# Selective scan on one core: VectorE evacuates a summed tile behind the scan of a step, not between its product and its scan

## The chip, the cores and the metric

The kernel runs on one core of one Trainium2 chip. The metric is the time of one execution on the device in microseconds (us), taken as the median of three runs. The engines are named as in the profile: PE is TensorE, DVE is VectorE, ACT is ScalarE, POOL is GpSimd, SP is SyncE, which here only issues transfers.

## The reference

The input `x` has 8 images of 96 channels and 48 x 48 pixels (L = 2304 positions). Two blocks follow each other, each with a residual. The first is a state-space block, the second an attention block. What the change touches is the selective scan of the first:

```python
def step(h, xs_t):
    d_t, u_t, B_t, C_t = xs_t
    dA = jnp.exp(d_t[..., None] * A)
    h = h * dA + (d_t * u_t)[..., None] * B_t[:, :, None, :]
    y = jnp.einsum('bkdn,bkn->bkd', h, C_t)
    return (h, y)
...
x_dbl = jnp.einsum('bkdl,kcd->bkcl', xs, x_proj_w)
...
ys = selective_scan(xs, delta, A, Bs_, Cs_, Ds.reshape(K, D_INNER))
ys = ys[:, 0:2] + ys[:, 2:4, :, ::-1]
```

There are K = 4 directions through the image, 192 channels and 16 states per channel. The scan runs along all 2304 positions. The attention block (8 heads of 12 channels over the 2304 positions) is

```python
attn = jax.nn.softmax(jnp.einsum('bhnd,bhmd->bhnm', q, k) * SCALE, axis=-1)
out = jnp.einsum('bhnm,bhmd->bhnd', attn, v)
```

## The kernel before, in words

All eight images ("batches") go through the core one after the other. While batch b is scanned, the attention of batch b-1 is computed between the steps of the scan, so seven scans carry an attention with them; the first carries the convolution front of batch 1 instead, and the last attention runs alone. Between two scans stands a part without steps (layer norm, projections, depthwise convolution).

**Tiles and steps.** A tile is 8 channels x 16 states = 128 rows, so a direction has 24 tiles. A tile is scanned along L in three chunks of 768 positions, and one chunk is one *step*: 72 steps a direction. A direction is written as three *stretches* (q = 0, 1, 2) of 24 steps (t = 0 to 23), eight tiles each. There are 8 x 4 x 3 = 96 stretches and 2304 steps.

**One step t**, engine by engine:

- PE broadcasts the chunk of delta times u into a pair of PSUM banks (`broadcast_u`, L1803 and L1804); two such slots alternate, so it waits until the scan of step t-2 is done (semaphore `h_ready`).
- ACT makes exp(delta A) in a ring of six (L1238).
- DVE multiplies the broadcast chunk by B in PSUM (`mult_b`, L1457, the *product*), then scans (`scan_chunk`, L1478), which waits for the product (`b_ready`), for ACT (`da_ready`), for the scan before (`h_ready`) and for POOL having read the older of two state buffers (`hc_ready`).
- POOL multiplies the scanned states by C (L1016).
- When all three chunks of a tile are there, PE sums the 16 states into one PSUM bank, `BANK_Y` (`sum_tile`, L1816). The four parts of a tile's sum are spread: parts 0 and 1 in the step with t % 3 = 2, parts 2 and 3 in the next one, t % 3 = 0, behind that step's broadcast; a score matmul of the attention stands between two parts. The last part raises `hc_used`. Part 0 of the next tile waits for `y_ev`, since there is one such bank.
- DVE copies the summed tile out of the bank (`y_evacuate`; L1490 copies in directions 0 and 2, L1488 adds in 1 and 3). It waits for `hc_used` and raises `y_ev`. This happens in the steps with t % 3 = 0, for the tile two back. The last two tiles of a direction are evacuated behind its last step.

**Beside the steps** of a stretch, three *jobs* prepare delta and u of the next direction: SP loads `job_d` and `job_u` (L562, L563; `LOAD_JOB = (0, 5, 11)`), PE projects (L1845; `JOB_START = (4, 9, 15)`), ACT and POOL do the softplus and split the product into three parts. In a scan with attention PE also makes scores (L1896) and the products with v (L1828), three score tiles a step, and ACT their exponentials (L1251). Each engine works strictly in the order that is written out in its loop.

SP issues the chunks of delta for the ring in order too, each when a scan is done (L492), and behind the first of them in a stretch the load of job 0.

Of the kernel before, what the change touches and what calls it, by code (L numbers as in the profile page):

```python
# [26 lines left out]
NS = NG // 2  # L27
# [26 lines left out]
STRETCHES = K * NS  # L54
FRONT = K * NS - NS
# [83 lines left out]
def build(nc, NB, a, out):  # L139
    ctx = ExitStack()  # L140
    with ctx:
# [130 lines left out]
        def piece(c):  # L272
            return slice(c * PC, (c + 1) * PC)

        def bank(i, p=128, n=PC):
            return ps[0:p, i, 0:n]
# [101 lines left out]
        def rep_third(j, kk, i):  # L378


            slot = j * (SPT + 1) + (i - kk) % (SPT + 1)
            return rep[:, slot * SC:(slot + 1) * SC]
# [6 lines left out]
        def u_slot(t, lo=0, hi=SC):  # L389
            return flat[:, U0 + t % 2 * 1024 + lo:U0 + t % 2 * 1024 + hi]  # L390
# [31 lines left out]
        def stat_bank(fb):  # L422

            return 1 if isinstance(fb, int) and fb == 1 else 2
# [16 lines left out]
        def apart(engine):  # L441


            engine.sem_inc(passed[engine.engine], 1)
# [933 lines left out]
        def _(dve):  # L1378
# [24 lines left out]
            def front_step(fb, f, t):  # L1403

                if f:
                    return
                if 3 <= t < 6:
                    if t == 3:
                        dve.wait_ge(s["f_loaded"], (fb + 1) * 16)
                        apart(dve)  # L1410
                    for c in (2 * (t - 3), 2 * (t - 3) + 1):
                        dve.bn_stats(f_stats[:, 6 * c:6 * c + 6], xs[:, piece(c)]).then_inc(s["f_stat"], 1)
                if t == 6:
                    dve.wait_ge(s["f_stat"], fb * 7 + 6)
                    apart(dve)
                    dve.bn_aggr(f_mv[:, :], f_stats[:, :]).then_inc(s["f_stat"], 1)
                if t == 10:
                    dve.wait_ge(s["f_mean"], fb + 1)
                    apart(dve)
                    dve.tensor_copy(f_gn[:, 0:1], ps[0:C, stat_bank(fb), 0:1]).then_inc(s["f_dev"], 1)  # L1420
                    dve.wait_ge(s["f_dev"], fb * 3 + 1)
                    apart(dve)
                    dve.tensor_tensor(f_gn[:, 1:2], f_mv[:, 0:1], f_gn[:, 0:1], ALU.subtract)\
                       .then_inc(s["f_dev"], 1)
                    dve.wait_ge(s["f_dev"], fb * 3 + 2)
                    apart(dve)
                    dve.scalar_tensor_tensor(out=f_gn[:, 3:4], in0=f_gn[:, 1:2], scalar=f_gn[:, 1:2],
                                             in1=f_mv[:, 1:2], op0=ALU.mult, op1=ALU.add)\
                       .then_inc(s["f_dev"], 1)
# [21 lines left out]
            def mult_b(kidx, kk, q, t, first):  # L1451

                if first and t < SPT:

                    dve.wait_ge(rep_loaded[0][t], 16 * (kidx + 1))
                dve.wait_ge(s["ubc"], kidx * DSTEPS + q * BODY + (t + 1))
                dve.tensor_tensor(u_slot(t), u_slot(t), rep_third(0, kk, t % SPT), ALU.mult)\  # L1457
                   .then_inc(s["b_ready"], 1)

            def scan_chunk(kidx, kk, q, t, first):  # L1460

                X = kidx * DSTEPS + q * BODY + t
                back = KS_ORDER[kk] >= 2
                dve.wait_ge(s["da_ready"], X + 1)
                if not (first and t < 2):

                    dve.wait_ge(s["hc_ready"], X - 1)
                if not (first and t == 0):
                    dve.wait_ge(s["h_ready"], X)
                dve.wait_ge(s["b_ready"], X + 1)  # L1470
                init = 0.0
                if t % SPT:
                    prev = h_ring[(t + 1) % 2]
                    init = prev[:, 0:1] if back else prev[:, SC - 1:SC]
                o, d0, d1 = h_ring[t % 2], da_ring[t % RD], u_slot(t)
                if back:
                    o, d0, d1 = o[:, ::-1], d0[:, ::-1], d1[:, ::-1]
                dve.tensor_tensor_scan(o, d0, d1, init, ALU.mult, ALU.add).then_inc(s["h_ready"], 1)  # L1478

            def y_evacuate(kidx, q, T, add, parts_of=None):  # L1480

                if parts_of is not None:
                    dve.wait_ge(s["q_stored"], (parts_of + 1) * 48)

                dve.wait_ge(s["hc_used"], kidx * NT + q * (2 * TG) + (T + 1))
                dst = y_acc[:, bass.ds(q * (2 * TG * YP) + T * YP, YP)]
                if add:
                    dve.tensor_tensor(dst, bank(BANK_Y, n=YP), dst, ALU.add).then_inc(s["y_ev"], 1)  # L1488
                else:
                    dve.tensor_copy(dst, bank(BANK_Y, n=YP)).then_inc(s["y_ev"], 1)  # L1490

            def leftover(f, t):

                if t == COPY_O:
                    dve.wait_ge(s["pv_done"], f * MB)
                    dve.tensor_copy(att_o, bank(BANK_PV)).then_inc(s["o_copied"], 1)  # L1496

            def stretch(b, kk, q, first, ab, more, scan=True):
                inside = ab is None
                kidx = b * K + kk if scan else None  # L1500
                att, att_first = ab is not None, first and kk == 0
                for t in range(BODY):
                    if scan:
                        mult_b(kidx, kk, q, t, first)
                        if kk == 2 and first and t == 2 * SPT:

                            dve.wait_ge(s["y_stored"], b * (2 * NS * 256) + NS * 256)
                        if t % SPT == 0 and not (first and t < 2 * SPT):
                            y_evacuate(kidx, q, t // SPT - 2, kk % 2,
                                       ab if kk == 0 and first and t == 2 * SPT else None)  # L1510
                    if att and not att_first:
                        leftover(ab * STRETCHES + kk * NS + q, t)
                    if scan and inside and kk * NS + q < FRONT:
                        front_step(1, kk * NS + q, t)
                    if scan:
                        scan_chunk(kidx, kk, q, t, first)

            def front_norm(fb):

# [18 lines left out]
            def directions(b, ab, more, fb):  # L1538
                for kk in range(K):
                    kidx = b * K + kk  # L1540
                    stretches(dve, lambda q, first: stretch(b, kk, q, first, ab, more))
                    if kk + 1 == K and fb is not None:
                        front_sums(fb)
                    for T in (2 * TG - 2, 2 * TG - 1):
                        y_evacuate(kidx, NS - 1, T, kk % 2)
                if ab is not None:
                    leftover((ab + 1) * STRETCHES, COPY_O)
                if fb is not None:
                    front_step(fb, 0, 10)
# [105 lines left out]
            def attention(ab):  # L1655
                for kk in range(K):
                    stretches(dve, lambda q, first: stretch(None, kk, q, first, ab, False, False))
                leftover((ab + 1) * STRETCHES, COPY_O)
# [495 lines left out]
```

## Time and profile before

| | |
|---|---|
| median of three runs | 10117.13 us (10106.07 to 10135.11) |
| span of the profiled execution | 10102.8 us |
| busy share of the span | PE 78%, DVE 72%, ACT 64%, POOL 60% |
| product L1457 | 2304 instructions, 944 ns each |
| scan L1478 | 2304 instructions, 1752 to 1813 ns each by its buffers |
| evacuation, L1490 and L1488 | 2 x 384 instructions, 299 and 298 ns each |

The span runs from the first to the last instruction of one profiled execution; the median lies 14.3 us above it. A busy time says how long an engine's own instructions took; a timeline shows start, duration and, in brackets, the idle time in front of an instruction and what ended it. The durations of instructions that follow each other on one engine overlap by some hundredths of a microsecond, so what an instruction costs its engine is read from start to start.

### The profile page before, as it was taken

What the parts mean: (1) busy time and instruction counts of PE and PEld (TensorE: products, weight loads), DVE (VectorE), ACT (ScalarE), POOL (GpSimd) and SP (SyncE); (2) the same over time, 40 slices, a digit from 0 to 9 for tenths busy, and PEclk for the clock granted to TensorE, in tenths of its full rate; (3) what the DMA queues carried; (4) which work ended last, traced back from release to release, by engine and by line L of the source; (5) the groups of instructions that cost most, each with busy time, mean ns of one, the idle gap of its engine ahead of it and who ended that gap; (6) DMA issues with size and microseconds to landing.
All of it is one profiled execution on the core that took longest, in us unless ns stands there. A gap on an engine that the chain in (4) does not pass through costs nothing.

```text
span 10102.8 us, 176447 instructions
## 1 busy us (share of the span) xinstructions
PE 7866.5 (78%) x54736; PEld 2569.1 (25%) x54736; DVE 7322.5 (72%) x6576; ACT 6466.3 (64%) x11830; POOL 6076.6 (60%) x4450
## 2 busy tenths in 40 slices
PE   5576668888788887888778887888878884888768
PEld 2122222222222232222322222222222221222212
DVE  1788848886688866888488875888668895889620
ACT  2343348775577746777477764877468783777578
POOL 0677627774477735777267763877448783777310
PEclk7565579897898978998788987988789995989789
DMA  2556525654356625565256552565345652565300
GB/s 62 165 182 196 182 72 185 190 187 126 123 187 186 186 86 165 186 187 175 74 185 191 186 162 87 187 192 181 113 137 187 193 184 79 187 189 181 109 27 20
DMA packets 767149, 1534.77 MB, mean 152 GB/s; under 512 B 85304, under 2 KB 411428, under 8 KB 757232
## 3 DMA queue, kind: packets, MB, share of 16 engines
q1 hardware_dynamic: 761584, 1520.71, 48.2%
q8 instruction: 471, 7.72, 0.3%
q14 instruction: 486, 3.98, 0.1%
q10 hardware_dynamic: 4608, 2.36, 0.1%
HBM read 1270.29 MB, written 252.44 MB: 151 GB/s over the span
## 4 chain that ended last, share of the span: by engine, by line
PE 37%; issue 19%; DVE 14%; ACT 11%; DMA 9%; POOL 5%; SPq 4%; ACTq 1%; DVEq 0%; POOLq 0%
PE ps L1896 7%; DMA job_u<-u_scratch 6%; PE ps L1828 6%; PE ps L1762 5%; PE ps L1816 5%; ACT probs_buf L1251 4%; DVE rings L1478 4%; DVE ps L1457 3%; DVE job_buf L1478 3%; POOL hc_buf L1016 2%; PE ps L1803 2%; PE ps L1845 1%; PE ps L2012 1%; ACT rings L1238 1%; PE ps L2011 1%
## 5 line engine op out<-in xcount | busy, mean ns | idle before, releaser
L1251 ACT ACTIVATE probs_buf<-ps 128x384 f32<-128x384 f32 x6912 | 3151.0, 491 | 1168.1 <-PE ps L1896 1102.9
L1016 POOL TENSOR_TENSOR hc_buf<-rings,rep 128x768 f32<-128x768 f32 x1152 | 2094.0, 1818 | 1220.6 <-DVE rings L1478 794.6
L1896 PE MATMUL ps<-qp_buf,kp_buf 108*128 108x384 bf16 x6912 | 2282.3, 351 | 616.4 <-ACT probs_buf L1251 283.2
L1016 POOL TENSOR_TENSOR hc_buf<-job_buf,rep 128x768 f32<-128x768 f32 x1152 | 2094.8, 1818 | 979.1 <-DVE job_buf L1478 970.1
L1457 DVE TENSOR_TENSOR ps<-ps,rep 128x768 f32<-128x768 f32 x2304 | 2175.9, 944 | 506.6 <-PE ps L1804 383.3
L1828 PE MATMUL ps<-probs_buf,v_buf 128*13 128x384 f32 x13824 | 1571.1, 529 | 75.0 <-DVE att_buf L1496 43.9
L1816 PE MATMUL ps<-hc_buf,sum_states 128*32 128x144 f32 x24576 | 1496.8, 331 | 145.0 <-POOL hc_buf L1016 111.3
L1803 PE MATMUL ps<-st_buf,pick_channel 96*128 96x512 bf16 x2304 | 1005.5, 436 | 588.4 <-DVE rings L1478 231.0
L1478 DVE TENSOR_TENSOR_SCAN job_buf<-rings,ps 128x768 f32<-128x768 f32 x768 | 1368.4, 1782 | 100.5 <-ACT rings L1238 55.2
L1896 PEld LDWEIGHTS ps<-qp_buf,kp_buf 108*128 108x128 bf16 x6912 | 648.5, 97 | 3087.2 <-ACT probs_buf L1251 2132.5
L1238 ACT ACTIVATE st_buf<-st_buf,a_cols 128x768 f32<-128x768 f32 x1152 | 1062.2, 927 | 88.0 <-DMA st_buf<-delta_scratch 87.8
L1238 ACT ACTIVATE rings<-rings,a_cols 128x768 f32<-128x768 f32 x1152 | 1065.9, 927 | 79.8 <-DMA rings<-delta_scratch 79.7
L1816 PEld LDWEIGHTS ps<-hc_buf,sum_states 128*32 128x32 f32 x24576 | 565.7, 118 | 1033.6 <-issue 926.6
L1478 DVE TENSOR_TENSOR_SCAN rings<-st_buf,job_buf,ps 128x768 f32<-128x768 f32 x384 | 696.2, 1813 | 79.8 <-POOL hc_buf L1016 28.5
L1478 DVE TENSOR_TENSOR_SCAN rings<-rings,job_buf,ps 128x768 f32<-128x768 f32 x384 | 696.1, 1813 | 53.4 <-ACT rings L1238 4.0
L1478 DVE TENSOR_TENSOR_SCAN job_buf<-st_buf,rings,ps 128x768 f32<-128x768 f32 x384 | 695.4, 1811 | 43.2 <-POOL hc_buf L1016 2.2
L1804 PE MATMUL ps<-st_buf,pick_channel 96*128 96x256 bf16 x2304 | 701.0, 304 | 0.0
L1478 DVE TENSOR_TENSOR_SCAN rings<-st_buf,ps 128x768 f32<-128x768 f32 x384 | 672.7, 1752 | 34.8 <-ACT st_buf L1238 20.8
L339 POOL TENSOR_TENSOR rep<-rep,job_buf 96x1152 f32<-96x1152 f32 x128 | 333.3, 2623 | 461.4 <-ACT job_buf L323 461.4
L1092 ACT ACTIVATE job_buf<-ps,dt_bias_a 128x384 f32<-128x384 f32 x192 | 111.3, 580 | 554.0 <-PE ps L1845 553.8
L1803 PEld LDWEIGHTS ps<-st_buf,pick_channel 96*128 96x128 bf16 x2304 | 231.9, 101 | 896.3 <-DVE rings L1478 304.2
L1845 PE MATMUL ps<-job_d,dt_proj_a 12*128 12x384 f32 x384 | 212.7, 639 | 243.4 <-DMA job_u<-u_scratch 243.4
(196 smaller groups left out, 7851.1 us busy)
## 6 DMA issues: line engine op xcount, KB each, us to landing
st_buf<-delta_scratch SPq DMA_DIRECT2D x1152, 384.0 KB
rings<-delta_scratch SPq DMA_DIRECT2D x1152, 384.0 KB
part_scratch<-job_buf SPq DMA_DIRECT2D x1152, 72.0 KB, 3.2
st_buf<-part_scratch SPq DMA_DIRECT2D x192, 432.0 KB, 6.9
rep<-xd_scratch SPq DMA_DIRECT2D x192, 384.0 KB
job_u<-u_scratch SPq DMA_DIRECT2D x192, 192.0 KB
delta_scratch<-job_buf SPq DMA_DIRECT2D x192, 192.0 KB, 4.8
qp_buf<-qk_scratch SPq DMA_DIRECT2D x864, 36.0 KB
```

The lines of the kernel that those rows point to most:

```text
L339: pool.tensor_tensor(dst, dst, tmp[i % 3], ALU.add).then_inc(s["tap_added"], 1)
L1016: pool.tensor_tensor(hc[tile % 2][:, chunk(kk, v)], h_ring[t % 2], rep_third(1, kk, v), ALU.mult).then_inc(s["hc_ready"], 1)
L1238: act.activation(da_ring[t % RD], da_ring[t % RD], ACT.Exp, scale=a_cols[:, bass.ds(q * (2 * TG) + (k * NG * TG + t // SPT), 1)])\
L1251: act.activation(probs[(m % 2) * HG + h], bank(slots["score", p]), ACT.Exp, scale=SCALE)\
L1457: dve.tensor_tensor(u_slot(t), u_slot(t), rep_third(0, kk, t % SPT), ALU.mult)\
L1478: dve.tensor_tensor_scan(o, d0, d1, init, ALU.mult, ALU.add).then_inc(s["h_ready"], 1)
L1762: ins = pe.matmul(square(bank(2 + i, p)), conv_w[i][:, tap * p:(tap + 1) * p], window(pads[i][:, :], tap, 8), start=(tap == 0), stop=(tap ...
L1803: pe.matmul(u_slot(t, 0, 512), pick(t), src[:, 0:512], start=True, stop=True)
L1804: pe.matmul(u_slot(t, 512, SC), pick(t), src[:, 512:SC], start=True, stop=True).then_inc(s["ubc"], 1)
L1816: ins = pe.matmul(ps[32 * j:32 * j + 32, BANK_Y, 0:YP], sum_states[:, 32 * i:32 * i + 32], hc[T % 2][:, col:col + YP], start=(i == 0), sto ...
L1828: ins = pe.matmul(ps[32 * h:32 * h + 13, BANK_PV, 0:PC], v_cols[:, m * HEADS + hg * HG + h, :], probs[(m % 2) * HG + h], start=(m == 0), s ...
L1896: pe.matmul(bank(slots["score", p]), k_parts[:, h, m * 128:(m + 1) * 128], q_ring[:, (kk * NS + q) % 2, h, :], start=True, stop=True).then ...
```

## The change

In `stretch` on DVE the evacuation (with the two waits that go with it in single steps) moves from behind the product to behind the scan of the same step. Nothing else is changed: the other engines, the transfers and the buffers stay as they are. The two evacuations at the end of a direction are not in this loop and stay where they were. 22 of 24 tiles of a direction are moved, 704 of 768 in all.

```diff
                 for t in range(BODY):
                     if scan:
                         mult_b(kidx, kk, q, t, first)
-                        if kk == 2 and first and t == 2 * SPT:
-
-                            dve.wait_ge(s["y_stored"], b * (2 * NS * 256) + NS * 256)
-                        if t % SPT == 0 and not (first and t < 2 * SPT):
-                            y_evacuate(kidx, q, t // SPT - 2, kk % 2,
-                                       ab if kk == 0 and first and t == 2 * SPT else None)
                     if att and not att_first:
                         leftover(ab * STRETCHES + kk * NS + q, t)
                     if scan and inside and kk * NS + q < FRONT:
                         front_step(1, kk * NS + q, t)
                     if scan:
                         scan_chunk(kidx, kk, q, t, first)
+                        if kk == 2 and first and t == 2 * SPT:
+
+                            dve.wait_ge(s["y_stored"], b * (2 * NS * 256) + NS * 256)
+                        if t % SPT == 0 and not (first and t < 2 * SPT):
+                            y_evacuate(kidx, q, t // SPT - 2, kk % 2,
+                                       ab if kk == 0 and first and t == 2 * SPT else None)
```

The instructions of DVE at an ordinary tile (steps t = 11 to 13 of a stretch; the scans carry the opcode of a scalar_tensor_tensor in this listing), before:

```order
L1478 SCALAR_TENSOR_TENSOR job_buf<-rings,ps 128x768 [waits h_ready,b_ready,hc_ready,da_ready]
L1457 TENSOR_TENSOR ps<-ps,rep 128x768 [waits ubc]
L1490 COPY y_acc<-ps 128x144 [waits hc_used]
L1478 SCALAR_TENSOR_TENSOR rings<-st_buf,ps 128x768 [waits h_ready,b_ready,hc_ready,da_ready]
L1457 TENSOR_TENSOR ps<-ps,rep 128x768 [waits ubc]
```

and of the change:

```order
L1478 SCALAR_TENSOR_TENSOR job_buf<-rings,ps 128x768 [waits h_ready,b_ready,hc_ready,da_ready]
L1457 TENSOR_TENSOR ps<-ps,rep 128x768 [waits ubc]
L1478 SCALAR_TENSOR_TENSOR rings<-st_buf,ps 128x768 [waits h_ready,b_ready,hc_ready,da_ready]
L1490 COPY y_acc<-ps 128x144 [waits hc_used]
L1457 TENSOR_TENSOR ps<-ps,rep 128x768 [waits ubc]
```

The copy has moved from between a product and its scan to between that scan and the next product. The second place is the first evacuation of a batch's first direction (t = 6, q = 0), which waits once for the stores of q, before:

```order
L1457 TENSOR_TENSOR ps<-ps,rep 128x768 [waits ubc]
L1483 REGISTER_ALU
L1485 ISA [waits q_stored]
L1490 COPY y_acc<-ps 128x144 [waits hc_used]
L1478 SCALAR_TENSOR_TENSOR rings<-st_buf,ps 128x768 [waits h_ready,b_ready,hc_ready,da_ready]
```

and of the change:

```order
L1457 TENSOR_TENSOR ps<-ps,rep 128x768 [waits ubc]
L1478 SCALAR_TENSOR_TENSOR rings<-st_buf,ps 128x768 [waits h_ready,b_ready,hc_ready,da_ready]
L1483 REGISTER_ALU
L1485 ISA [waits q_stored]
L1490 COPY y_acc<-ps 128x144 [waits hc_used]
```

The scan now stands ahead of both waits. On PE, ACT, POOL and SP the order is the same before and after.

## Rows read from the trace of the kernel before

**Rows 1.** The page: its head and the busy times of the engines.
```profile
span 10102.8 us, 176447 instructions
PE 7866.5 (78%) x54736; PEld 2569.1 (25%) x54736; DVE 7322.5 (72%) x6576; ACT 6466.3 (64%) x11830; POOL 6076.6 (60%) x4450
```

**Rows 2.** Timeline of DVE, one stretch with attention, from its step 11.
```profile
3023.44 1.81 DVE L1478 TENSOR_TENSOR_SCAN job_buf<-rings,ps 128x768 f32<-128x768 f32 x1 [0.71 <-ACT rings L1238]
3025.17 0.94 DVE L1457 TENSOR_TENSOR ps<-ps,rep 128x768 f32<-128x768 f32 x1
3026.02 0.30 DVE L1488 TENSOR_TENSOR y_acc<-ps,y_acc 128x144 f32<-128x144 f32 x1
3026.24 1.75 DVE L1478 TENSOR_TENSOR_SCAN rings<-st_buf,ps 128x768 f32<-128x768 f32 x1
3027.92 0.94 DVE L1457 TENSOR_TENSOR ps<-ps,rep 128x768 f32<-128x768 f32 x1
3028.99 1.81 DVE L1478 TENSOR_TENSOR_SCAN job_buf<-st_buf,rings,ps 128x768 f32<-128x768 f32 x1
```

**Rows 3.** Windows scan 11 to 23, 84 attention stretches: length, PE, PEld, DVE, ACT, POOL.
```profile
1604.72:1638.14 33.42, 29.16 (x276) 9.46 (x276) 32.35 (x29) 28.90 (x56) 32.49 (x27) 1.00 0.59 190
...
sum 2842.65, PE 2496.18 PEld 794.86 DVE 2720.17 ACT 2445.55 POOL 2666.20; mean PE 29.72 PEld 9.46 DVE 32.38 ACT 29.11 POOL 31.74
```

**Rows 4.** Windows from product 0 to product 5, 56 stretches (q over 0).
```profile
9402.56:9416.68 14.12, 11.72 (x100) 3.63 (x99) 13.86 (x14) 11.50 (x22) 9.12 (x5) 1.00 0.55 170
sum 931.07, PE 736.63 PEld 208.17 DVE 781.48 ACT 640.12 POOL 633.96; mean PE 13.15 PEld 3.72 DVE 13.95 ACT 11.43 POOL 11.32
```

**Rows 5.** Timeline of DVE, same stretch as rows 2: steps 5, 9 and 10.
```profile
3004.18 0.97 DVE L1457 TENSOR_TENSOR ps<-ps,rep 128x768 f32<-128x768 f32 x1 [3.74 <-PE ps L1804]
...
3017.01 0.31 DVE L1488 TENSOR_TENSOR y_acc<-ps,y_acc 128x144 f32<-128x144 f32 x1 [0.38 <-PE ps L1816]
...
3018.90 0.94 DVE L1457 TENSOR_TENSOR ps<-ps,rep 128x768 f32<-128x768 f32 x1
```

**Rows 6.** Timeline of SP's issues at the start of that stretch.
```profile
2988.57 0.37 SPq L563 DMA_DIRECT2D job_u<-u_scratch  x1
```

**Rows 7.** Windows from product 5 to scan 11, the 84 stretches of rows 3.
```profile
sum 1706.14, PE 1551.54 PEld 475.07 DVE 1464.62 ACT 1416.52 POOL 1173.60; mean PE 18.47 PEld 5.66 DVE 17.44 ACT 16.86 POOL 13.97
```

**Rows 8.** Waits of DVE: who waited for whom, total us, times, longest.
```profile
DVE y_acc L1490 <- PE ps L1816: 157.0, 88, 8.0
DVE y_acc L1488 <- PE ps L1816: 89.8, 77, 4.0
```

**Rows 9.** Timeline of DVE at the end of a direction.
```profile
3133.78 1.81 DVE L1478 TENSOR_TENSOR_SCAN job_buf<-rings,ps 128x768 f32<-128x768 f32 x1
3135.51 0.28 DVE L1488 TENSOR_TENSOR y_acc<-ps,y_acc 128x144 f32<-128x144 f32 x1
3139.73 0.31 DVE L1488 TENSOR_TENSOR y_acc<-ps,y_acc 128x144 f32<-128x144 f32 x1 [3.94 <-PE ps L1816]
```

**Rows 10.** Timeline of DVE, first stretch of batch 2, steps 6 and 7.
```profile
2709.80 0.31 DVE L1490 COPY y_acc<-ps 128x144 f32<-128x144 f32 x1 [7.48 <-PE ps L1816]
...
2711.93 0.97 DVE L1457 TENSOR_TENSOR ps<-ps,rep 128x768 f32<-128x768 f32 x1 [0.16 <-PE ps L1804]
```

**Rows 11.** Timeline of PE in the stretch of rows 2, around the evacuation of step 9.
```profile
3014.59 0.38 PE L1803 MATMUL ps<-st_buf,pick_channel 96*128 96x512 bf16 x1
...
3015.01 0.45 PE L1816 MATMUL ps<-hc_buf,sum_states 128*32 128x144 f32 x8
...
3016.49 0.45 PE L1816 MATMUL ps<-hc_buf,sum_states 128*32 128x144 f32 x8
...
3018.22 0.35 PE L1804 MATMUL ps<-st_buf,pick_channel 96*128 96x256 bf16 x1
```

**Rows 12.** Windows from scan 11 to scan 23, the 12 stretches of batch 0.
```profile
sum 447.38, PE 336.54 PEld 107.20 DVE 393.07 ACT 177.53 POOL 387.00; mean PE 28.05 PEld 8.93 DVE 32.76 ACT 14.79 POOL 32.25
```

**Rows 13.** Waits of POOL from scan 11 to scan 23 of the stretch in rows 2.
```profile
POOL hc_buf L1016 <- DVE rings L1478: 1.0, 2, 0.5
POOL hc_buf L1016 <- DVE job_buf L1478: 1.0, 2, 0.8
```

## The prediction

> **What bounds the kernel now.** I read the page first: no engine is busy over 78% of the span, DVE 72% [rows 1]. That is a mean over stages, so the next view is DVE's timeline inside a stretch. There three parts look different, and the windows views give each part's length over all stretches.
>
> *Part C, scan 11 to scan 23.* DVE runs without a gap [rows 2]. Read from start to start: product to scan 1.07 us (3027.92 to 3028.99), scan to product 1.73 (3023.44 to 3025.17), so an ordinary step takes 2.80. A step with an evacuation: product to copy 0.85, copy to scan 0.22, scan to product 1.68, together 2.75. The point is that the distance from product to scan is 1.07 with the copy and 1.07 without it: the scan needs the product's result, and the copy fills the time in which DVE would wait for that. The copy is free where it stands, or even 0.05 better than free. Twelve steps, four of them with a copy, make 8 x 2.80 + 4 x 2.75 = 33.40, and the window of one stretch reads 33.42 [rows 3]. Over 84 stretches the sum is 2842.65, 33.84 each: only 0.44 above that floor. In part C DVE sets the pace.
>
> *Part A, product 0 to product 5 (q = 1, 2).* The shortest window is 14.12, the mean 931.07 / 56 = 16.63 [rows 4]. The other 2.5 us are a wait at product 5, 3.74 in the stretch shown [rows 5]: PE stands in step 4 before job 0 for its load, issued at 2988.57 [rows 6], right behind the last scan of the stretch before. This runs from that scan to product 5 whatever DVE does between.
>
> *Part B, product 5 to scan 11.* The floor is 4 x 2.80 + 2 x 2.75 + 1.07 = 17.77, the mean 1706.14 / 84 = 20.31 [rows 7]. Here PE and ACT are catching up after the job: the evacuation of step 9 waits 0.38 for PE's sum [rows 5], and scan 11 still waits 0.71 for ACT [rows 2].
>
> **What the change removes.** DVE waited 157.0 + 89.8 = 246.8 us for the sums [rows 8]. Of this the second evacuation at each direction's end, which is not moved, takes about 3.94 [rows 9], times 32 directions = 126. So 121 us belong to the 704 moved ones. Seven of them are the first of a direction 0 with attention, with 7.48 each [rows 10], 52 together. The other 69 lie nearly all at steps 6 and 9, in part B.
>
> Behind the scan, these waits end before DVE arrives. But what is late next is the broadcast of the following step, on the same PE. In the stretch shown the copy of step 9 waits for the sum that starts at 3016.49, and the broadcast of step 10 starts its second half at 3018.22 and takes 0.35, ready at 3018.57 [rows 11]. Product 10 started at 3018.90 [rows 5]: at most 0.33 can be won. In the seven long waits the next product itself waited 0.16 for its broadcast [rows 10]: nothing is won.
>
> **What it adds.** In the new place scan to copy takes 1.73, as at a direction's end (3133.78 to 3135.51) [rows 9]. Copy to product does not occur in the trace. The nearest row is copy to scan, 0.22 [rows 2], and I take it; the upper bound is the copy's own 0.30 plus 0.05 for a product that no longer overlaps, 0.35. Nothing excludes a lower end of 0, if the product overlapped the whole copy; then only the lost 0.05 is paid. A step with an evacuation then takes 1.07 + 1.73 + 0.22 = 3.02 instead of 2.75: **0.27 us a tile** (0.05 to 0.40), 190 us if all 704 were paid in full.
>
> The Trainium skill, page "VectorE: DVE Perf Modes", section "The DRAIN you can't avoid", says that the next Vector op does not start until the pipe is empty and that a semaphore after an op costs nothing extra. By that a copy would cost the same in either place, and part C would stay at 33.4. The 1.07 with and without a copy [rows 2] speaks against it here.
>
> Does the later copy hold anybody up? PE's first sum of the next tile waits for `y_ev`; it stands behind the broadcast two steps on, which waits for this step's scan. The sum starts 0.42 behind the start of its broadcast (3014.59 to 3015.01) [rows 11], so at the earliest 1.75 + 0.42 = 2.17 after the scan's start; the copy is done after 1.73 + 0.30 = 2.03. The margin is 0.14, with a semaphore on either side: no new wait, but a thin one. Behind the two waits that move with the copy (`y_stored`, `q_stored`) now stands the next product rather than the scan; POOL and SP wait for the scan, not for the copy.
>
> **The sum, part by part.**
>
> - Part C, 84 stretches: 4 x 0.27 = 1.08 each is 91 if nothing swallows it. The present waits there, 2842.65 - 84 x 33.40 = 37 us, come from PE and ACT around job 2 (step 15), and a DVE that is later meets less of them: between 91 - 37 = 54 and 91. I take 75, since the delay by step 15 to 17 is 0.27 to 0.54, the size of the mean wait.
> - Batch 0, part C: 447.38 / 12 = 37.3 [rows 12], so PE sets the pace in most stretches; I take half of 12 x 1.08, 6.
> - Part A: steps 0 and 3 cost 0.54, hidden by the 2.5 us before product 5. Without the job's wait (last direction; window 14.12) it is paid: some 3 x 0.54 = 2.
> - Part B: steps 6 and 9 cost 0.54 and win 0.3 to 0.4; the rest is hidden by scan 11's wait for ACT. I take 0.05 x 84 = 4, and 2 for the last direction.
>
> Together 75 + 6 + 2 + 6 = **+89 us**. Against the profiled execution, 10102.8 + 89 = 10191.8; the median of the runs lies 14.3 above that span, so 10206, 0.9% slower. With the copy's price between 0.05 and 0.35 more per tile the main term alone moves by some 45 up and 70 down; the forecast's own range is 10145 to 10265. 0.3%, or 30 us, is about what a measurement of this kernel tells from no change.
>
> **Rivals.**
>
> - *The full price* (0.10): the waits of parts A and B do not hide it, because the load of job 0 and ACT's pace move with DVE after all. 190 us: 10307. For it: SP's load is issued behind a scan. Against: that scan lies before the evacuations in question.
> - *Nothing shows* (0.15, of which 0.04 for the next case): POOL is busy 2666.20 of 2842.65 in part C [rows 3], 94%; if POOL set the pace there, a later DVE would meet nothing: 10117, within 30. Against: in one stretch POOL waits only for DVE, four times [rows 13], and no scan there waits for POOL. The same time comes out if the copy costs DVE as much in its old place as in the new one: the sum is then near 0, since little of the waits is won. This is what the rule of the Trainium skill above would make of it.
> - *Faster* (0.08): scans 6 and 9 start up to 7.48 and 0.38 earlier, and with them SP's next loads, which wait for scans. If part B shortened by all the removed waits, 121 us would be won against 83 for the rest: -38 or so, 10080. It decides from 89 us on, three quarters of the waits. Against: the broadcasts are PE's, and PE does not wait for DVE in part B.
> - *A new wait* (0.03): the margin of 0.14 before the next tile's sum is gone; PE is behind in part B, and 2 x 0.2 us in 84 stretches add 34: 10240.
>
> My forecast has 0.64. Faster by over 0.3%: 0.08; within: 0.16; slower: 0.76. The range 10105 to 10285 holds the forecast's cases, most of "nothing shows", the new wait and a part of the full price, about 0.82.
>
> **What the profile of the changed kernel would show.** In part C, scan to copy 1.73 and copy to product 0.22, a step of 3.02, and windows of 34.4 to 34.7 where 33.84 was the mean. The waits of both copies for PE fall from 246.8 to near 126 plus some 40 that remain at the seven long places. Part A stays at 16.6 with a shorter wait at product 5, part B at 20.3. I am wrong if copy to product is near 0, if part C's windows stay (POOL would then show no idle time), or if part B is over 0.5 us shorter.

## The result and the profile after

The changed kernel takes 10181.74 us (median of 4 runs, 10167.51 to 10206.29), the kernel before, measured beside it, 10119.25 us (4 runs, 10106.07 to 10135.11). The ratio is 1.0063 with a 95% interval of 1.0045 to 1.0081: slower by 62 us, where 89 were forecast. The spans of the profiled executions differ by as much, 10165.4 - 10102.8 = 62.6.

The page of the changed kernel, head and busy times:

```profile
span 10165.4 us, 176447 instructions
PE 7840.4 (77%) x54736; PEld 2560.6 (25%) x54736; DVE 7363.5 (72%) x6576; ACT 6472.5 (64%) x11830; POOL 6080.5 (60%) x4450
```

Beside [rows 1] nothing stands out: DVE is busy 41 us longer, of 62. The timeline of DVE in part C shows the price of one tile:

```profile
3046.69 0.94 DVE L1457 TENSOR_TENSOR ps<-ps,rep 128x768 f32<-128x768 f32 x1
3047.77 1.75 DVE L1478 TENSOR_TENSOR_SCAN rings<-st_buf,ps 128x768 f32<-128x768 f32 x1
3049.44 0.28 DVE L1488 TENSOR_TENSOR y_acc<-ps,y_acc 128x144 f32<-128x144 f32 x1
3049.64 0.96 DVE L1457 TENSOR_TENSOR ps<-ps,rep 128x768 f32<-128x768 f32 x1
3050.73 1.81 DVE L1478 TENSOR_TENSOR_SCAN job_buf<-st_buf,rings,ps 128x768 f32<-128x768 f32 x1
```

Product to scan is still 1.08, now with nothing in between; scan to copy is 1.67, copy to product 0.20, so the step takes 2.95 where [rows 2] gave 2.75. The product behind a copy is 0.02 longer (0.96, and 1.09 to its scan). Together a tile costs 0.21 us. The scan in front of the copy is one of the short ones, 1.75, although no copy stands ahead of it: that is where the forecast's 0.27 went wrong.

The windows of the changed kernel, cut at the same instructions as [rows 3, 4, 7]: one of part C and the sum of 84, then the sums of part A (56 stretches) and part B (84). Columns: length, then busy us by engine.

```profile
1612.03:1646.30 34.27, 29.25 (x276) 9.45 (x276) 32.67 (x29) 29.18 (x56) 32.57 (x27) 1.00 0.61 189
...
sum 2896.47, PE 2495.26 PEld 796.07 DVE 2744.91 ACT 2466.49 POOL 2661.06; mean PE 29.71 PEld 9.48 DVE 32.68 ACT 29.36 POOL 31.68
...
sum 946.33, PE 749.81 PEld 208.39 DVE 790.05 ACT 638.52 POOL 636.40; mean PE 13.39 PEld 3.72 DVE 14.11 ACT 11.40 POOL 11.36
...
sum 1706.87, PE 1553.10 PEld 474.20 DVE 1467.54 ACT 1415.19 POOL 1179.47; mean PE 18.49 PEld 5.65 DVE 17.47 ACT 16.85 POOL 14.04
```

Part C is 53.8 us longer in sum (2896.47 - 2842.65), part A 15.3, part B 0.8. The window shown is 34.27 where its counterpart was 33.42. So most of the loss lies in part C, the part in which DVE sets the pace. The waits of DVE for PE, first one line of the kernel before, then three of the changed one:

```profile
DVE ps L1457 <- PE ps L1804: 383.3, 213, 40.0
...
DVE ps L1457 <- PE ps L1804: 414.2, 241, 41.3
...
DVE y_acc L1490 <- PE ps L1816: 102.1, 24, 5.9
...
DVE y_acc L1488 <- PE ps L1816: 52.2, 16, 4.0
```

The evacuations wait 154.3 us, 92.5 less than in [rows 8], and yet the kernel is slower. What is left are the ends of the directions and the seven long waits at the start of a batch, now 5 to 6 us each. The product's wait for its broadcast (L1457) has grown by 30.9 us.

### The profile page after: what moved, and what is told of

Its sections match the earlier page's. It is cut to its first block, busy times and chain, and to the rows that moved or that the text cites. A ratio compares the mean times of both kernels' runs of the same rounds, so it can differ in the third digit from the quotient of the medians.

```text
span 10165.4 us, 176447 instructions
## 1 busy us (share of the span) xinstructions
PE 7840.4 (77%) x54736; PEld 2560.6 (25%) x54736; DVE 7363.5 (72%) x6576; ACT 6472.5 (64%) x11830; POOL 6080.5 (60%) x4450
## 4 chain that ended last, share of the span: by engine, by line
PE 32%; issue 20%; DVE 18%; ACT 10%; DMA 9%; POOL 5%; SPq 4%; ACTq 1%; DVEq 0%; POOLq 0%
DVE ps L1457 7%; PE ps L1896 5%; DMA job_u<-u_scratch 5%; PE ps L1762 5%; PE ps L1828 5%; DVE rings L1478 4%; ACT probs_buf L1251 4%; PE ps L1816 4%; DVE job_buf L1478 3%; POOL hc_buf L1016 2%; PE ps L1803 2%; PE ps L1845 1%; PE ps L2012 1%; PE ps L2042 1%; PE ps L2011 1%
## 5 line engine op out<-in xcount | busy, mean ns | idle before, releaser
L1457 DVE TENSOR_TENSOR ps<-ps,rep 128x768 f32<-128x768 f32 x2304 | 2185.7, 949 | 525.5 <-PE ps L1804 414.2
L1478 DVE TENSOR_TENSOR_SCAN rings<-st_buf,ps 128x768 f32<-128x768 f32 x384 | 673.4, 1754 | 88.8 <-POOL hc_buf L1016 25.6
```

## The experiments

Eleven kernels were run, the ratios always against the kernel before on the same chip. Of the theories, number 1 is the forecast's: the copy is free in the gap between product and scan and costs its own time behind the scan, which shows only where DVE sets the pace.

**Which steps pay.** In two runs the copies move behind the scan in one half of a stretch alone. The edit of the first, against the changed kernel and shortened:

```diff
                         mult_b(kidx, kk, q, t, first)
+                        if not (t >= 12):
+                            ...
+                            if t % SPT == 0 and not (first and t < 2 * SPT):
+                                y_evacuate(...)
...
                         scan_chunk(kidx, kk, q, t, first)
-                        if t % SPT == 0 and not (first and t < 2 * SPT):
-                            y_evacuate(...)
+                        if t >= 12:
+                            ...
+                            if t % SPT == 0 and not (first and t < 2 * SPT):
+                                y_evacuate(...)
```

The second run has `t < 12` where this one has `t >= 12`.

> The copy goes behind the scan in the steps 12 to 21 alone (part C), 384 of the 704 moved tiles. Theory 1 (part C pays, because there the copy fills the gap between product and scan for nothing and DVE sets the pace; parts A and B hide theirs): part C's windows (scan 11 to scan 23) lengthen like those of the whole change, by 0.6 to 0.7 us each on the mean of 84 and to a floor of 34.26, and nearly all of the loss is here: +50 to +62 us, ratio 1.005 to 1.006. Theory 2 (every moved copy costs the same, wherever it stands): 384/704 of the whole change's loss of 62 us, +34 us, ratio 1.0033, and parts A and B make up the rest in the next run.

> The copy goes behind the scan in the steps 0 to 9 alone (parts A and B), 320 of the 704 moved tiles. Theory 1: part C's windows stay at 33.8 on the mean (floor 33.40); part B stays within 0.2 us of 20.3, since the broadcast of the next step is late instead of the sum; part A gains little in length since the load of job 0 ends last there: 0 to +15 us, ratio 1.000 to 1.0015. Theory 2 (the same cost everywhere): +28 us, ratio 1.0028. Theory 3 (removed waits are a gain of their own): -30 us or more, 0.997 or below, part B shorter by 0.4 us or more.

The late half gave 1.0054 (1.0039 to 1.0069), the early half 1.0002 (0.9988 to 1.0016). The sums of the windows of part C, late half first:

```profile
sum 2906.49, PE 2499.30 PEld 795.84 DVE 2745.51 ACT 2465.78 POOL 2662.73; mean PE 29.75 PEld 9.47 DVE 32.68 ACT 29.35 POOL 31.70
```

```profile
sum 2837.97, PE 2497.78 PEld 794.53 DVE 2720.06 ACT 2445.72 POOL 2652.80; mean PE 29.74 PEld 9.46 DVE 32.38 ACT 29.12 POOL 31.58
```

Part C is longer by 64 us in the first and not in the second. 384 of the 704 copies carry the loss, and 320 cost nothing that can be measured: the uniform price (theory 2) is out, and so is a gain from the removed waits (theory 3), since the early half removes 71 us of DVE's waits for the sums (246.8 to 175.7, of the 92.5 that the whole change removes) and wins nothing.

**Is it the place, or the later release of the bank?** Here the evacuations stay in their old place, and an instruction of the same size is added, which adds two constants into a tile that nothing reads:

```diff
+        spare = sb("spare", [128, YP])
...
                         scan_chunk(kidx, kk, q, t, first)
+                        if t % SPT == 1:
+                            dve.tensor_tensor(spare[:, :], x_proj[0][:, 0:YP], x_proj[0][:, 112:112 + YP], ALU.add)
```

> The same additional instruction behind the scan of the steps with t % 3 = 1; the evacuations stay in their old place. Theory 1: nothing is waited for between a scan and the next product, so each costs 0.20 to 0.22 us: part C's floor 33.40 + 4 x 0.21 = 34.25, and, as no copy moves and no wait for PE's sums is touched, the loss is that of the whole change: +50 to +65 us, ratio 1.005 to 1.0065. If the loss of the change came from the later release of the PSUM bank instead, this run would be within 10 us of the kernel before.

1.0071 (1.0053 to 1.0089), somewhat above the expected range. No copy moves here and no bank is released later (PE's waits for `y_ev` are those of the kernel before, within 2.4 us), and the loss is at least that of the change. Time on DVE is enough to explain it, then, and PE's wait for `y_ev` is not needed. The same instruction between product and scan, the other half of this pair, did not do what was expected:

> The kernel before, with one more DVE instruction of 128x144 (two constants added into a tile that nothing reads) between product and scan in the steps with t % 3 = 1, 768 of them; the evacuations stay where they were. Theory 1 (the scan waits for the product's result anyway, 0.22 us that an instruction there fills): product to scan stays at 1.07 to 1.10 in these steps too, part C at 33.4 (floor), the whole at 0 to +10 us, ratio 0.999 to 1.001. Rival (an instruction costs DVE its 0.2 us in any place, as the drain rule of the Trainium skill, page VectorE: DVE Perf Modes, would have it): product to scan 1.27, part C's floor +0.85, the whole +50 to +62 us, as in the next run.

It came out at 1.0536 (1.0516 to 1.0556), 530 us slower. The timelines of DVE and POOL in that run:

```profile
3205.77 0.94 DVE L1458 TENSOR_TENSOR ps<-ps,rep 128x768 f32<-128x768 f32 x1
3206.62 2.56 DVE L1513 TENSOR_TENSOR spare<-x_proj_a 128x144 f32<-128x144 f32 x1
3209.10 1.80 DVE L1479 TENSOR_TENSOR_SCAN job_buf<-st_buf,rings,ps 128x768 f32<-128x768 f32 x1
```

```profile
3206.24 1.82 POOL L1017 TENSOR_TENSOR hc_buf<-rings,rep 128x768 f32<-128x768 f32 x1
3208.01 1.00 POOL L355 TENSOR_TENSOR job_buf<-job_buf 128x384 f32<-128x384 f32 x1
```

The added instruction takes 2.56 us and ends at 3209.18, 0.17 behind the end of POOL's second instruction at 3209.01. This is no single case: 748 of the 768 started while POOL was at work, and nine in ten of these ended 0.16 to 0.17 us behind the end of a POOL instruction (worked out from the starts and durations). Behind the scan, 437 of the 768 started with POOL idle, and the median was 0.28. The Trainium skill, page "SBUF — State Buffer", section "Who interferes with whom", states that a DVE instruction with two SBUF inputs contends with a GpSimd instruction that reads SBUF; this run agrees, with a mean of 1.35 us over 768 of them. So the filler was badly chosen, and two further runs put others into the gap.

In the first a reduction with one SBUF input stands in the same place:

```diff
-                            dve.tensor_tensor(spare[:, :], x_proj[0][:, 0:YP], x_proj[0][:, 112:112 + YP], ALU.add)
+                            dve.tensor_reduce(spare[:, 0:1], x_proj[0][:, 0:YP], mybir.AxisListType.X, ALU.add)
```

> The run that was 5% slower, with its added instruction replaced: between product and scan of the steps with t % 3 = 1 stands a reduction of 128x144 with one SBUF input (into a column that nothing reads), where an addition of two SBUF inputs stood. Theory 1 with the port as the cause of the 5%: the reduction takes about 0.3 us, product to scan stays at 1.07 to 1.10, part C's floor at 33.4 to 33.5, the whole -5 to +15 us, ratio 0.9995 to 1.0015. If the place in these steps is the cause (the scan held up by anything ahead of it there), the ratio is 1.02 or above again and the reduction over 1 us long.

1.0003 (0.9994 to 1.0012). Its group, and its timeline:

```profile
L1513 DVE TENSOR_REDUCE spare<-x_proj_a 128x1 f32<-128x144 f32 x768 | 225.0, 293 | 0.0
```

```profile
3043.70 0.95 DVE L1458 TENSOR_TENSOR ps<-ps,rep 128x768 f32<-128x768 f32 x1
3044.57 0.29 DVE L1513 TENSOR_REDUCE spare<-x_proj_a 128x1 f32<-128x144 f32 x1
3044.79 1.81 DVE L1479 TENSOR_TENSOR_SCAN rings<-rings,job_buf,ps 128x768 f32<-128x768 f32 x1
```

768 instructions of 0.29 us, 225 us of busy time, cost nothing that can be measured: product to scan is 1.09. The gap is free for one of them, in a step without an evacuation too. (Step 1 of a stretch with attention is an exception: there a copy of the attention, L1496 in the kernel before, fills the gap already, and with the reduction the distance from product to scan grows from 1.31 to 1.52 in the median.)

**How much fits into the gap.** A second instruction in front of the copy, in the old place and, in another kernel, in the new one:

```diff
                         if t % SPT == 0 and not (first and t < 2 * SPT):
+                            dve.wait_ge(s["hc_used"], kidx * NT + q * (2 * TG) + (t // SPT - 2 + 1))
+                            dve.tensor_tensor(spare[:, :], bank(BANK_Y, n=YP), x_proj[0][:, 0:YP], ALU.add)
                             y_evacuate(kidx, q, t // SPT - 2, kk % 2,
```

> The kernel before, with a second instruction of 128x144 in the old place (it adds the summed tile in PSUM and a constant into a tile that nothing reads, ahead of the copy; one SBUF input, where the filler of the run that was 5% slower had two). Theory 1 with a gap of 0.22 us that one copy fills: product to scan is 0.85 + 2 x 0.22 = 1.29 in steps with an evacuation, part C's floor 33.40 + 4 x 0.22 = 34.28, the whole +45 to +65 us, ratio 1.0045 to 1.0065. If the 530 us of the filler with two SBUF inputs came from its place and not from its second SBUF input, this run would be over 3% slower, its added instruction over 1 us long; if a copy in the gap were free however many there are, the ratio would be 1.000.

> The changed kernel with the same second instruction behind the scan, ahead of the copy. Theory 1: DVE pays each of the two, 0.20 to 0.22 us: part C's floor 34.26 + 4 x 0.2 = 35.06 to 35.14, the whole twice the loss of the change, +110 to +135 us against the kernel before, ratio 1.011 to 1.0135. If the copy behind the scan costs a fixed amount (a lost overlap between scan and product) and not its own time, the second one is nearly free and the ratio stays at 1.006 to 1.0075.

In the gap: 1.0083 (1.0070 to 1.0097); behind the scan: 1.0147 (1.0131 to 1.0163). The first one's timeline:

```profile
3052.03 0.94 DVE L1458 TENSOR_TENSOR ps<-ps,rep 128x768 f32<-128x768 f32 x1
3052.88 0.30 DVE L1511 TENSOR_TENSOR spare<-ps,x_proj_a 128x144 f32<-128x144 f32 x1
3053.10 0.30 DVE L1489 TENSOR_TENSOR y_acc<-ps,y_acc 128x144 f32<-128x144 f32 x1
3053.31 1.75 DVE L1479 TENSOR_TENSOR_SCAN rings<-st_buf,ps 128x768 f32<-128x768 f32 x1
```

Product to scan is 1.28: 0.21 above the 1.07 of [rows 2], so the gap holds one copy and the second is paid. Behind the scan both are paid: a window of part C reads

```profile
1626.10:1661.23 35.13, 29.75 (x284) 9.39 (x276) 33.53 (x32) 29.65 (x56) 32.47 (x27) 1.00 0.60 183
```

which is 33.40 + 8 x 0.216. It is no fixed loss of overlap. Both ratios lie above what was expected, by 0.1 to 0.2%. For the one in the gap parts A and B are longer too, by 16.6 and 15.7 us in sum (as worked out from the starts); that the copies there still wait for PE and hold up what stands behind them is a possible reason, not a shown one. For the other the reason is open.

**The 0.06 us.** Every chunk's scan starts from the constant 0.0; the carry between chunks is left out:

```diff
                 init = 0.0
-                if t % SPT:
+                if False:
                     prev = h_ring[(t + 1) % 2]
```

> The kernel before, in which every chunk's scan starts from the constant 0.0; the carry from the chunk before is left out (the scans still wait for each other). It asks where the 0.06 us come from by which the prediction overrated the price (0.27 against 0.21). Reading 1: a scan that starts from a constant is 0.06 us shorter than one that starts from a column of the scan before, with or without a copy ahead of it: all scans take 1.75, scan to product 1.67 everywhere, part C's floor falls from 33.40 to 33.40 - 8 x 0.06 = 32.9, and the whole by 20 to 45 us, ratio 0.9955 to 0.998. Reading 2 (the prediction's: the copy ahead of a scan shortens it): the scans without a copy ahead stay at 1.81 and part C's floor at 33.40, ratio 1.000.

0.9959 (0.9946 to 0.9972). The groups of scans of that kernel:

```profile
L1478 DVE TENSOR_TENSOR_SCAN rings<-st_buf,ps 128x768 f32<-128x768 f32 x768 | 1345.9, 1752 | 108.3 <-POOL hc_buf L1016 32.8 <-ACT st_buf L1238 22.0 <-issue 0.7
L1478 DVE TENSOR_TENSOR_SCAN job_buf<-rings,ps 128x768 f32<-128x768 f32 x768 | 1345.2, 1752 | 109.3 <-ACT rings L1238 63.4 <-POOL hc_buf L1016 7.0 <-DVE ps L1457 3.4
```

All take 1752 to 1754 ns. The short scan belongs to the constant start of a tile's first chunk, which is the chunk of the evacuating step, and not to the copy. Reading 1 holds: part C's shortest window is 32.91, where 32.9 was expected, and its sum is 22 us shorter (worked out from the starts). Where the rest of the 0.41% lies is open.

**One step later, in the gap.** If the gap is free in every step, a copy one step later has its sum ready and still costs DVE nothing:

```diff
...
-                        if t % SPT == 0 and not (first and t < 2 * SPT):
+                        if t % SPT == 1 and not (first and t < 2 * SPT):
                             y_evacuate(kidx, q, t // SPT - 2, kk % 2,
-                                       ab if kk == 0 and first and t == 2 * SPT else None)
+                                       ab if kk == 0 and first and t == 2 * SPT + 1 else None)
```

> All 704 copies one step later, between the product and the scan of the steps with t % 3 = 1 (behind two products and a scan since their tile's sum was begun). Theory 1 (the gap between product and scan is free in any step; the removed waits win little, since the next broadcast is late on the same PE): product to scan with a copy stays at 1.07, part C's floor stays 33.40, DVE's waits for the sums fall from 246.8 us to 126 + 40 to 55, and the whole lies between -35 and +5 us, ratio 0.9965 to 1.0005. Theory 3 (the removed waits are worth their 121 us once the copy is free): -100 us or more, ratio 0.990 or below. If PE's wait for the later release of the bank counts (it is released some 0.7 us later than in the change), part B lengthens by 0.5 us or more and the whole is +40 us or more.

1.0029 (1.0018 to 1.0040), slower, and outside what theory 1 expected (0.9965 to 1.0005). On DVE part C is as expected:

```profile
3031.44 1.75 DVE L1478 TENSOR_TENSOR_SCAN rings<-st_buf,ps 128x768 f32<-128x768 f32 x1
3033.11 0.94 DVE L1457 TENSOR_TENSOR ps<-ps,rep 128x768 f32<-128x768 f32 x1
3033.96 0.30 DVE L1488 TENSOR_TENSOR y_acc<-ps,y_acc 128x144 f32<-128x144 f32 x1
3034.18 1.81 DVE L1478 TENSOR_TENSOR_SCAN job_buf<-st_buf,rings,ps 128x768 f32<-128x768 f32 x1
```

Product to scan with the copy is 1.07, the scan without a copy ahead is the short one, the scan behind the copy the long one, and part C's sum is 2843.78, as before. Step 1 is the exception again: the attention's copy (L1496) stands in the gap, and product to scan is 1.53 there, against 1.31 in that stretch of the kernel before (2988.97 to 2990.28).

```profile
2994.64 0.94 DVE L1457 TENSOR_TENSOR ps<-ps,rep 128x768 f32<-128x768 f32 x1
2995.49 0.30 DVE L1488 TENSOR_TENSOR y_acc<-ps,y_acc 128x144 f32<-128x144 f32 x1
2995.70 0.55 DVE L1496 COPY att_buf<-ps 128x384 f32<-128x384 f32 x1
2996.17 1.80 DVE L1478 TENSOR_TENSOR_SCAN job_buf<-st_buf,rings,ps 128x768 f32<-128x768 f32 x1
```

That alone does not lengthen part A: the reduction pays the same in step 1, and its part A is 927.6 in sum (worked out from the starts), against 931.07. In front of PE's sums stands now, in the view of that line,

```profile
  DVE y_acc L1488: 188.8, 254
...
  DVE y_acc L1490: 105.1, 193
```

294 us, against 63 in the kernel before and 97 in the changed one. This view adds up the idle time in front of the matmuls (PE) and in front of their weight loads (PEld), which pass at the same time: of the 294, 140 are PE's and 154 PEld's. Two more kernels do this for one half of a stretch each, with the same condition on t as in the first pair:

> The copies of steps 12 to 21 alone one step later, in the gap between product and scan (part C); the others stay in their old place. It asks where the 0.29% of the run with all copies one step later come from. Theory 1 (the gap is free wherever it is; PE waits for the bank's later release, which costs only where PE sets the pace, in parts A and B): part C's floor stays at 33.40, the whole within 10 us of the kernel before, ratio 0.999 to 1.001. If a copy in the gap of a step with t % 3 = 1 costs DVE something after all, or PE's wait counts in part C too, +15 us or more, 1.0015 or above.

> The copies of steps 0 to 9 alone one step later, in the gap (parts A and B). Theory 1: all of the 0.29% is here, +20 to +35 us, ratio 1.002 to 1.0035, with PE's waits for the release 130 us or more where the kernel before has 63, and part C unchanged at 33.8. If it is spread over all copies, 320/704 of it, +13 us, 1.0013; if it was a matter of the chip or of chance, 1.000.

The early half: 1.0021 (1.0009 to 1.0033), as theory 1 expected. The late half: 0.9971 (0.9960 to 0.9983), faster than both kernels, and 29 us faster where theory 1 expected at most 10. Together the halves do not make the 0.29% of all copies. The waits for the bank do not decide by themselves: they are 214 us in the late half and 153 in the early one, counted as above, and the one with more of them is the faster. That those of the early half cost what it loses, as theory 1 has it, is not shown. Part C's sum is 2853.67 in the late half, not shorter, and the sums of part A show the difference, late half first:

```profile
sum 905.35, PE 730.90 PEld 215.33 DVE 781.75 ACT 658.76 POOL 616.14; mean PE 13.05 PEld 3.85 DVE 13.96 ACT 11.76 POOL 11.00
```

```profile
sum 956.50, PE 756.22 PEld 211.24 DVE 790.71 ACT 635.00 POOL 641.17; mean PE 13.50 PEld 3.77 DVE 14.12 ACT 11.34 POOL 11.45
```

25.7 us less than [rows 4] and 25.4 more. Part A ends with the job, whose load is issued 1.7 us behind product 0 on the mean in all three kernels; PE starts the job 11.3 us behind product 0 in the late half, 11.7 in the kernel before and 12.2 in the early half (all worked out from the starts). The load decides in the smaller part of the windows only: PE waits for it in 23, 22 and 16 of the 54 that have a job.

What differs is the clock that PE is granted. It falls from its upper level (2.4 GHz, 1.00 in the rows) to the lower (1.2 GHz, 0.50) between product 0 and product 3 in 7 of these 54 windows in the late half, in 32 in the kernel before and in 45 in the early half; over all of part A it is 0.91, 0.85 and 0.83. Here are 3.41 us of the same stretch, some 4 us behind its product 0, before, late half, early half (the clock is the third number from the end):

```profile
1871.40:1874.81 3.41, 3.41 (x21) 0.73 (x20) 3.28 (x4) 1.19 (x3) 2.19 (x2) 0.50 0.56 163
...
1878.21:1881.62 3.41, 3.21 (x31) 1.14 (x31) 3.28 (x4) 2.52 (x5) 2.21 (x2) 1.00 0.56 158
...
1877.72:1881.13 3.41, 3.40 (x26) 0.75 (x26) 3.28 (x4) 0.98 (x2) 1.98 (x2) 0.50 0.57 163
```

Part A of that stretch takes 15.99, 14.11 and 16.97 us. What PE did ahead of this, in the kernel before (product 0 at 1867.58) and in the late half (1874.39):

```profile
1869.54 0.34 PE L1896 MATMUL ps<-qp_buf,kp_buf 108*128 108x384 bf16 x1 [0.86 <-ACT probs_buf L1251]
1870.44 0.39 PE L1803 MATMUL ps<-st_buf,pick_channel 96*128 96x512 bf16 x1 [0.57 <-DVE rings L1478]
...
1869.98 0.45 PE L1824 MATMUL ps<-hc_buf,sum_states 128*32 128x144 f32 x8 [0.56 <-DVE y_acc L1488]
...
1876.84 0.34 PE L1904 MATMUL ps<-qp_buf,kp_buf 108*128 108x384 bf16 x1 [0.87 <-ACT probs_buf L1251]
```

In the kernel before PE stands idle twice in the first 3 us behind product 0, and then its clock falls. In the late half PE waits 0.56 us for the bank already 4.4 us ahead of product 0; the work behind that comes later, one of the two idle times behind product 0 shrinks to 0.07, and the clock stays up. So the late copies seem to win by where they put PE's idle time, which none of the theories had foreseen: measured against theory 1 the gain is luck. No run changes the clock alone, and why all copies together lose 0.29%, with a clock of 0.86 in part A, stays open.

## Why the prediction was right, and where its size was off

The direction, the place and the mechanism held; the size of the main term was too large.

- *Part C sets the time, and the copy is free in the gap.* Shown: the late half of the copies carries the loss, a reduction in the gap costs nothing, the second copy in it costs 0.21.
- *0.27 us a tile.* Too much: measured 0.21. Copy to product was taken as 0.22 and is 0.20, and the product behind it costs 0.02 more, which evens out. What failed is the step "free where it stands, or even 0.05 better than free": the 1.68 instead of 1.73 behind a scan was read as the copy's doing, from the one place where a copy stands ahead of a scan. It belongs to the scan of a tile's first chunk, which starts from a constant, and moves nowhere.
- *Part C, +75.* It is +54. 84 x 4 x 0.214 = 72 us of price, of which 18 are swallowed by waits that were there before; 16 had been taken off. With the right price the term would have come out at 56.
- *Parts A and B, +8 together.* The early half alone measures 1.0002, so both are hidden, as forecast, but the reason given for part A holds only in part. It was read from one stretch, in which PE waits for the load of job 0. In the kernel before PE does so in 22 of 54 windows; in the other 32 it comes late to the job by itself, at a granted clock of 0.87, and part A still takes 15.6 us on the mean, where 14.12 is the floor. In the one profiled execution of the change part A is 15 us longer; the single windows scatter by 1 us against those of before, which makes 7 or 8 us for a sum of 56, so this is no more than a hint, and that half's own windows do not show it (932.53).
- *Batch 0, +6.* Its part C went from 447.38 to 451.01, +3.6.
- *Removed waits win nothing.* 92.5 us of DVE's waits are gone and nothing was won by it: the product's wait for its broadcast grew by 30.9, and the early half, which removes 71, stays at 1.0002. The share of the directions' ends was taken too high, from one of them: the 32 waits make 116 us, not 126 (worked out from the starts).
- *The new wait.* The margin of 0.14 was thin indeed: the weight loads (PEld) in front of the sums wait 33.5 us more for the bank, 94 times some 0.4 us; in front of the matmuls themselves it is 1.3 more. It did not matter for the loss, as the filler behind the scan shows, which has no later release and no smaller loss. One step later still the waits are longer, but they go with a gain in one half of the stretch and with a loss in the other.
- *The rivals.* The full price would have been 704 x 0.214 = 151 us; part A and B do hide theirs. "Nothing shows" failed with part C's windows, though POOL had been busy for 94% of them. The rule of the Trainium skill's page "VectorE: DVE Perf Modes" (section "The DRAIN you can't avoid"), that a semaphore after an op costs nothing extra, does not hold here: between a product and the scan that waits for it lie 0.22 us that an instruction without such a wait fills. In [rows 2] the scan starts 0.13 behind the end of the product that it reads, but 0.08 ahead of the end of a copy that it does not read. The same section says that a next op that is not held starts earlier, and the prediction left that out; the copy, which starts 0.85 behind the start of a product of 0.94, agrees with it. That the scan's wait for the product makes the 0.22 is read from these rows; no run takes the wait out.

## What to carry to other kernels

Between an instruction and the next one on the same engine that waits for its result there can be time in which one short instruction is free (here 0.22 us), if the place is not taken already, and moving that instruction to a place where nothing is waited for makes it cost its own time, even if it had waited for another engine in the old place. A wait that disappears is a gain only if what comes next is not late for the same reason; look at the slack of the following instruction before counting it. And before a small difference between two rows is put down to the edit, look whether the two instructions are the same ones: here they differed in how they start. When a small edit pays or gains where no sum says so, compare the granted clock of the same stretches before looking for a new wait.

## What was not expected of the hardware

- A 128x144 addition with two SBUF inputs on DVE took 0.28 us in the median behind the scan, where POOL was idle at the start of 437 of 768, and 1.32 us, up to 3.1, between product and scan, where POOL was at work at the start of 748; it ended 0.16 to 0.17 us behind the end of a POOL instruction. An instruction with one SBUF input in the same place took 0.29. That was some 530 us of this kernel.
- A scan of 768 columns that starts from a constant takes 1.75 us, one that starts from a column of a tile 1.80 to 1.81. With all scans of the first kind, the carry left out, the kernel is 0.4% faster.
- With a copy moved by one step on DVE, PE's clock falls to 1.2 GHz at the start of a stretch in 7 (late half) or 45 (early half) of 54 windows, where it was 32. Part A is 25.7 us shorter and 25.4 us longer with it.
